# First layer of a four-layer graph network: VectorE's operations of a block in another sequence

**Trace summary.** One profiled execution on the slowest core, in us unless ns is written; L12 is line 12 of the kernel. 1 busy time (PEld: TensorE's weight loads), 2 busy tenths in 40 slices (PEclk: granted clock), 3 DMA queues, 4 the chain that ended last, 5 costly groups with the idle time before them and its releaser, 6 DMA issues. The chain is left out here.

```text
span 11088.6 us, 165783 instructions
## 1 busy us (share of the span) xinstructions
PE 9209.3 (83%) x41198; PEld 6645.5 (60%) x41198; DVE 9301.8 (84%) x14740; ACT 8261.2 (75%) x16314; POOL 6964.4 (63%) x6233
## 2 busy tenths in 40 slices
PE   5888888888888239997998588888799979988996
PEld 2333333333333027776887477777688858877885
DVE  8999999999999888885555699999588858776876
ACT  4888888888888228885886488888488858876885
POOL 3444444456565427776777777776277757776776
PEclk8888888888888569998998799999799989998998
DMA  3444544545545348886996111111499969987995
GB/s 122 185 185 186 187 183 185 189 183 188 190 180 188 122 157 307 302 297 201 288 286 215 49 46 46 45 46 41 139 333 329 311 214 328 326 269 256 327 327 186
DMA packets 756460, 2256.61 MB, mean 204 GB/s; under 512 B 278617, under 2 KB 426734, under 8 KB 679886
## 3 DMA queue, kind: packets, MB, share of 16 engines
q10 hardware_dynamic: 161280, 1027.68, 25.6%
q1 hardware_dynamic: 394718, 984.91, 25.4%
q0 software_dynamic: 200304, 242.20, 9.2%
HBM read 1321.84 MB, written 932.33 MB: 203 GB/s over the span
## 5 line engine op out<-in xcount | busy, mean ns | idle before, releaser
L617 POOL DMA_INDIRECT h<-in_x,idx x1568 | 1670.8, 1066 | 1732.9 <-DVE PX L759 932.0
L707 ACT ACTIVATE PX<-PX,h 128x16 f32<-128x16 f32 x12544 | 2528.6, 295 | 6.4
L2065 PE MATMUL PS<-mhr,lhs 128*128 128x392 f32 x6272 | 1248.5, 355 | 195.8 <-DVE lhs L2229 195.5
L2032 POOL DMA_INDIRECT myg<-node_table,mix x784 | 1130.6, 1442 | 402.6 <-issue 238.9
L654 PE MATMUL PS<-M,minus_ident 128*128 128x512 f32 x1568 | 1130.5, 843 | 288.6 <-DVE M L743 288.4
L2128 ACT ACTIVATE mhr<-mhb 128x1568 fp32r<-128x1568 bf16 x784 | 1141.9, 1505 | 276.6 <-DVE mhb L2219 254.2
L2065 PEld LDWEIGHTS PS<-mhr,lhs 128*128 128x128 f32 x6272 | 1142.1, 192 | 278.3 <-ACT mhr L2128 217.9
L1545 PEld LDWEIGHTS PS<-every_weight,dstf 128*128 128x128 f32 x8960 | 1216.3, 191 | 136.7 <-DVE dstf L1677 38.3
L1545 PE MATMUL PS<-every_weight,dstf 128*128 128x144 f32 (+1 forms) x8960 | 1245.9, 282 | 26.7 <-DVE dstf L1677 26.2
L642 PE MATMUL PS<-waug,efT 17*128 17x256 f32 x6272 | 984.2, 442 | 144.6 <-DVE e L719 113.9
L642 PEld LDWEIGHTS PS<-waug,efT 17*128 17x128 f32 x6272 | 654.9, 206 | 733.0 <-issue 373.2
(11 more groups left out here) (436 smaller groups left out, 20595.9 us busy)
## 6 DMA issues: line engine op xcount, KB each, us to landing
softmax_maxima<-M SPq DMA_DIRECT2D x196, 1024.0 KB, 4.0
softmax_denominators<-ST SPq DMA_DIRECT2D x196, 1024.0 KB
softmax_numerators<-ST SPq DMA_DIRECT2D x196, 1024.0 KB
one_hot_rows_of_sources<-r0hb ACTq DMA_DIRECT2D x224, 896.0 KB
r1hb<-one_hot_rows_of_sources ACTq DMA_DIRECT2D x224, 896.0 KB
c0hb<-one_hot_rows_of_sources ACTq DMA_DIRECT2D x224, 896.0 KB
c1hb<-one_hot_rows_of_sources ACTq DMA_DIRECT2D x224, 896.0 KB
c2hb<-one_hot_rows_of_sources ACTq DMA_DIRECT2D x224, 896.0 KB
```

The source lines that it names most:

```text
L617: PO.indirect_dma_start(h[b.k][:, q, :], None, io["x"], bass.IndirectOffsetOnAxis(ap=idx[b.k][:, q:q + 1], axis=0))\
L707: act = S.activation(PX[b.k][:, 1, t, D * i:D * i + D], PX[b.k][:, 0, t, D * i:D * i + D], ACT.Copy, scale=h[b.k][:, t, i:i + 1])
L2032: PO.indirect_dma_start(yg[b.k][:, q, :], None, table8, bass.IndirectOffsetOnAxis(ap=ix[b.k][:, q:q + 1], axis=0)).then_inc(m_g[b.k], 16)
L2065: mm = PE.matmul(PS[:, 6 + k, 0:A7 // 2], lhs[(G * b.k + q) % 2][:, 2 * two + r, part, :], hr[(2 * G * b.k + j) % 4][:, r, k * A7 // 2:(k ...
```

**Starting point.**

| what | value |
|---|---|
| time, median of 3 | 11096.44 us |
| profiled execution, its own time | 11089.88 us |
| its span | 11088.6 us |
| VectorE busy over the span | 9301.8 us (84%) |
| first layer, 1300 to 2300 us of the span: VectorE busy | 994.19 us, 1657 operations |
| the same stretch: TensorE busy | 835.71 us, granted clock 0.82 |
| the same stretch: ScalarE busy | 831.18 us |
| the same stretch: GpSimd busy | 474.16 us |

**Computes.**

```python
w_m = (efeat @ W_msg + b_msg).reshape(E, in_f, -1)
w_a = (efeat @ W_attn + b_attn).reshape(E, in_f, -1)
h_src = feat[src][:, :, None]
e1 = w_m * h_src
e2 = w_a * h_src
seg_max = jax.ops.segment_max(e2, dst, num_segments=N)
ex = jnp.exp(e2 - seg_max[dst])
denom = jax.ops.segment_sum(ex, dst, num_segments=N)
attn = ex / denom[dst]
ft = jax.ops.segment_sum(e1 * attn, dst, num_segments=N)
return ft.sum(axis=1)
```

**Change tried.** The operations of `body` in `l0_vector` are the same as before, 30 of them in a block, in another sequence. In the old one `backward(a, 4)` stands right behind `backward(a, 3)`, whose result it reads, and at the end of the block `sum_step(c, 7)` right behind `sum_step(c, 6)`. In the new one another operation stands between each of these pairs. `logits(b, 0)` moves from the fourth to the second place, `exp_by_source(c)` ahead of `carried(c)`, and each sum step stands one place earlier among the forward steps. The waits of each operation and the other engines' sequences are unchanged.

```diff
                 if a:
                     backward(a, 0)
+                logits(b, 0)
+                if a:
+                    backward(a, 1)
+                if c:
+                    exp_by_source(c)
+                if a:
+                    backward(a, 2)
                 if c:
                     carried(c)
                 if a:
-                    backward(a, 1)
-                logits(b, 0)
-                if a:
-                    backward(a, 2)
-                if c:
-                    exp_by_source(c)
-                if a:
                     backward(a, 3)
-                    backward(a, 4)
                 if c:
                     messages(c, 0)
                 if a:
+                    backward(a, 4)
+                if c:
+                    sum_step(c, 0)
+                if a:
                     backward(a, 5)
                 if c:
-                    sum_step(c, 0)
+                    sum_step(c, 1)
                 if a:
                     backward(a, 6)
                 forward(b, 0)
                 if a:
                     factor(a)
                 if c:
-                    sum_step(c, 1)
+                    sum_step(c, 2)
                 forward(b, 1)
                 if c:
-                    sum_step(c, 2)
+                    sum_step(c, 3)
                 forward(b, 2)
                 logits(b, 1)
                 forward(b, 3)
                 if c:
-                    sum_step(c, 3)
-                forward(b, 4)
-                if c:
                     messages(c, 1)
-                for q in range(5, TB0):
+                for q in range(4, TB0):
                     forward(b, q)
                     if c:
-                        sum_step(c, q - 1)
-                if c:
-                    sum_step(c, TB0 - 1)
+                        sum_step(c, q)
```

**After the run.** The edit cost 1.8% of the run time.

The kernel with the new sequence takes 11293.96 us (median of 8 runs, 11277.88 to 11331.23) against 11094.54 us for the kernel before on the same chips. The ratio is 1.0183 with a 95% interval of 1.0171 to 1.0195: 1.8% slower, about 200 us. The runs spread over 53 us, those of before over 11 us.

A forecast was written before the change was run, and what follows sets the result against it. It took VectorE's own sequence to bound the first layer, at 18.1 us a block. Against 11094.54 us before, 0.23 us saved in each of 196 blocks, 45 us, gave a forecast of 11,052 us, range 11,037 to 11,080.

The forecast's parts named there:

- VectorE sets the pace of the layer: First layer: VectorE is busy 994 of 1000 us, one block in 18.1 us, so only shortening its own sequence counts.
- The gain, 45 us (41 to 59): VectorE's sequence in the first layer: removing two dependent pairs a block saves 0.23 us in each of 196 blocks.
- The 0.23 us a block: Two sum steps take 1.44 us instead of 1.32, two backward maximum steps 0.91 instead of 0.80.
- One short operation between result and reader is enough: VectorE's sequence: one operation in between removes the delay, as alternating sum and maximum steps already show none.
- TensorE's slack at the first logits shrinks from 1.0 to 0.5 us: First logits stand about 1.0 us earlier, TensorE's last subtraction 0.5 us later; at the lower clock some blocks may wait.
- The strongest way to miss: TensorE's slack is gone in most blocks, VectorE waits 0.2 to 0.5 us at the logits; time about 11,130 us.

**Why the prediction was wrong.**

It forecast 11,052 us, faster; measured was 11,294 us, 1.8% slower.

The main cause: in the new sequence GpSimd's gathers are held up by VectorE, and VectorE then waits for the gathered rows, 215.2 us in 29 waits against 20.4 us before. With the gathers replaced by plain loads from the sync queue the new order took 11132 us instead of 11294, about 160 us less by the ratios (1.0039 against 1.0183), while the old order did not change by the same edit (0.9994, interval 0.9984 to 1.0003). With two gaps put into the new sequence, 0.27 and 0.11 us in the block looked at, and no operation moved, the ratio was 1.0045, the longest gather fell from 6.19 to 1.90 us and the waits for rows were back at 21 us. What was only seen in the traces, and not taken apart, is why a gather slips through such a sequence at some moments of its start and is held for 4 us at others.

The second cause: TensorE delivers the first logits of a block too late. With the gathers out VectorE still waited 112.5 us for it, and with the first logits put back to their old place besides, the ratio fell from 1.0039 to 0.9955.

The Trainium skill bears on the held gathers: "SBUF — State Buffer", section "Who interferes with whom", has a VectorE instruction with two SBUF inputs contend with a GpSimd instruction that reads SBUF, since the second input comes through a shared read interface. Of the 366 gathers over 3.6 us in the new kernel, 365 agree in so far as they were let go at the end of a maximum step behind which an operation with a PSUM input came next, in 106 cases after a pause. Others do not: with the pair at the block's end alone taken apart, 188 gathers were let go at the end of the carried sums' product, with both inputs in SBUF and a maximum step of the same kind right behind it. The traces also differ from the same section's picture of a lock that is held for one whole instruction: a gather of 4.06 us outlasted seven VectorE operations of at most 0.74 us that followed each other without a gap; the measurement decides. Through which port the gathers were held, no run here shows.

Step by step:

- **VectorE sets the pace of the layer.** Right for the kernel before (994 us of 1000 busy), and wrong as a statement on the one after. This is the step that failed: "all the waits of the other engines there are idle time without a price". I read GpSimd's 474 us of 1000 as slack, and did not ask whether its operations depend on how VectorE's lie. They do: a gather took 1.07 us in the mean before and 2.00 after, between 300 and 3300 us. With that GpSimd had no pause left, and VectorE waited for it.
- **The gain, 45 us (41 to 59), from taking apart two pairs a block in which an operation read the result of the one right ahead.** Right in kind, and the size inside its range. The 0.23 us a block came from the rows of one block. Over the blocks between 300 and 3500 us the pair of maximum steps cost 0.12 us in the mean and the pair of sum steps 0.16, for the latter takes 0.12 us in some blocks and 0.18 in others: 54 us over 196 blocks. In the new order 83 of 195 block periods were 17.84 us. With the gathers out and the first logits at their old place, so with no pair and few waits, the kernel was 50 us faster than before (ratio 0.9955), 43 us faster than the old order without gathers. The pair at the block's end alone taken apart, with gathers, gave 29 us (ratio 0.9974).
- **One short operation between result and reader is enough.** Right: after a sum step the next operation starts 0.66 us later, while in a pair the second sum step started 0.78 us after the first at best.
- **TensorE's slack at the first logits shrinks from 1.0 to 0.5 us, and some blocks may wait.** Right in kind, mis-sized. Without the gathers 51 blocks of the new order took about 19.5 us; putting the first logits back to their old place brought some 93 us, and moving backward maximum steps 4 to 6 up instead gave a ratio of 0.9978. The forecast let TensorE's chain start 1 us earlier and its last subtraction come 0.5 us later. But the first subtraction waits for backward step 0, which kept its place at the block's start, and the next three for backward steps 2, 4 and 6, which started 0.53, 1.02 and 0.54 us later than before in a block without a wait. Only what waits for the first logits, as the second half of the logits' weights does, could start 1.0 us earlier. TensorE's waits for backward steps rose from 237 to 374 us in 3000. Its granted clock fell too: 0.82 in the kernel before, 0.78 in the new order without gathers, 0.81 with the logits back. Which of the two, the longer waits or the lower clock, takes more of the slack was not separated.
- **The strongest way to miss: 11,130 us, by waits of 0.2 to 0.5 us at the logits in most blocks.** The new order without gathers ended at 11132 us by waits at the logits, but in fewer blocks and longer (up to 1.6 us between 300 and 3300 us), so that the number agrees is in part luck. The real time was 160 us beyond it, through the engine that this sentence did not name.

The loss splits into -50 us for the sequence, +93 for TensorE's lateness and +160 for the held gathers. These are differences of ratios that follow each other from the kernel before to the new one, so their sum of 203 us has to agree with the measured 200 and proves nothing. Each carries the intervals of its ratios, up to some 20 us either way, and another order of the edits could split the loss otherwise. The trace of the new kernel gives a split of its own: 195 us more of waits for rows, 60 more for TensorE, 54 less for the pairs, together 201 us.

**What to carry to other kernels.**

A gap in a saturated engine's sequence may be serving someone else. Before closing gaps on VectorE beside gathers issued by GpSimd, add up one block's gathers as they would be if two of them took 4 us, as here, and compare with the block's period. And where two stages of a chain move towards each other (a result asked for earlier, its inputs made later), subtract both shifts from the slack, at every step of the chain and not at its last alone. Here the change could have been had in a smaller form: the pair at the block's end alone taken apart ran at 0.9974.

**What the runs showed of the hardware.**

- A gather's issue on GpSimd took 0.94 us while VectorE stood still and 0.94 to 1.25 us for 1527 of 1568 in the old order. It took up to 6.19 us beside a gapless run of VectorE operations with two SBUF inputs. A gap of 0.19 us ahead of one operation was enough to let it go on.
- Every gather over 1.3 us, in the kernels before and after and in those with two gaps and with the last pair alone taken apart (1417 in all), ended 0.81 to 0.84 us after the recorded end of a VectorE operation.
- A wait of a VectorE operation on the one right ahead costs by the operation and by the block. It was mostly 0.26 to 0.29 us behind a maximum step ahead of the factor, and 0.11 or 0.20 us ahead of a sum step. For the pairs of the old order it was mostly 0.11 us between two maximum steps, and 0.12 or 0.18 us between two sum steps.
